# Reordering the first three steps of a fused attention and ternary feed-forward block

### What is the reference?

```python
n = layernorm(x)
q, k, v = split(einsum('bse,ehd->bshd', n, w_qkv), 3)
probs = softmax(causal_mask(q @ k.T / sqrt(64)))
x = x + einsum('bshd,hde->bse', probs @ v, w_out)
h = layernorm(layernorm(x)) * ln1_g + ln1_b
h = gelu(h @ ternary(w1).T + b1)                       # 512 wide
h = layernorm(h) * ln2_g + ln2_b
out = x + h @ ternary(w2).T + b2
# ternary(w) = clip(round(w * s), -1, 1) / s,  s = 1 / mean(abs(w))
```

### What was edited?

The instructions stay the same in kind and number; their order changes on four engines, and two PSUM banks and three waits follow from it. ScalarE copies the first pair's q and k ahead of the high part of v's first half, and takes up the last w_qkv piece (`v_high(1)`, `w_high(2)`) after the first exponentials instead of ahead of them. VectorE does the first pair's low part ahead of `v_low(0)`, the second pair's after the first mask pass, `q_low(2)` one step later, and its copies of v in steps 2 and 3 instead of 1 and 2. GpSimd does `k_low(2)` after the first `normalise`, and each `join_qk` two steps later. TensorE makes one v product in each of steps 0 to 3, directly behind the scores.

```diff
--- before.py
+++ after.py
@@ -138,7 +138,7 @@
         ps_q = [(bank[6] if p % 2 else bank[4])[:, 0:S] for p in range(PAIRS)]
         ps_k = [bank[2][:, 0:S] if p == 0 else (bank[6] if p % 2 else bank[4])[:, S:] for p in range(PAIRS)]
         ps_xT = [bank[5][:, 0:P], bank[3][:, 0:P]]
-        ps_v = [bank[n] for n in (3, 5, 7, 3)]
+        ps_v = [bank[n] for n in (3, 5, 7, 7)]
         ps_out = [bank[{STEPS - 2: 6, STEPS - 1: 4}.get(s, 5)][:, 0:P] for s in range(STEPS)]
         ps_x1 = [bank[7][:, 0:P], bank[3][:, 0:P]]
         ps_hT = [bank[7][:, P:2 * P], bank[5][:, 0:P]]
@@ -222,7 +222,6 @@
 
         T_LAG, PV_LAG, X1_LAG = 2, 3, 4
         QK_AHEAD = 2
-        JOIN_AHEAD = 2
         ABS_SLOTS = [3, 4]
         SCALE_SLOT = 5
         END_STEPS = 1
@@ -322,15 +321,14 @@
 
             k_low(0)
             k_low(1)
-            v_low(1)
-            k_low(2)
-
-            for p in range(JOIN_AHEAD):
-                join_qk(p)
             for s in range(STEPS - END_STEPS):
+                if s == 0:
+                    v_low(1)
                 normalise(s)
-                if s + JOIN_AHEAD < PAIRS:
-                    join_qk(s + JOIN_AHEAD)
+                if s == 0:
+                    k_low(2)
+                if s < PAIRS:
+                    join_qk(s)
                 if s == PAIRS - 1:
                     w2_gains()
                 if s == PAIRS + 1:
@@ -394,13 +392,11 @@
 
             w_high(0)
             w_high(1)
+            qk_high(0)
             v_high(0)
-            qk_high(0)
-            v_high(1)
             qk_high(1)
-            w_high(2)
             for i in range(STEPS):
-                if i + QK_AHEAD < PAIRS:
+                if 1 <= i < PAIRS - QK_AHEAD:
                     qk_high(i + QK_AHEAD)
                 exponential(i, 0)
                 if T_LAG <= i < STEPS - 1:
@@ -408,6 +404,10 @@
                 exponential(i, 1)
                 if i == STEPS - 1:
                     probsT_copy(i - T_LAG)
+                if i == 0:
+                    qk_high(QK_AHEAD)
+                    v_high(1)
+                    w_high(2)
                 if i < QT:
                     v_copy(i)
             for s in range(STEPS - T_LAG, STEPS):
@@ -615,22 +615,23 @@
                 nc.vector.scalar_tensor_tensor(out=y[:, f], in0=ps_down[f], scalar=r3[:, f:f + 1],
                                                in1=x_bias[:, f], op0=ALU.mult, op1=ALU.add).then_inc(y_ready, 1)
 
+            qk_low(0)
             v_low(0)
-            qk_low(0)
-            qk_low(1)
             dve.wait_ge(consts, 2)
             for i in range(STEPS):
                 mask_and_max(i)
                 if i == 0:
-                    q_low(2)
+                    qk_low(1)
                 else:
                     invert(i - 1)
+                if i == 1:
+                    q_low(2)
                 if i in ABS_SLOTS:
                     weight_sum(ABS_SLOTS.index(i))
                 if i + QK_AHEAD < PAIRS:
                     qk_low(i + QK_AHEAD)
-                if 1 <= i <= QT:
-                    v_copy(i + 1)
+                if QT <= i < 2 * QT:
+                    v_copy(i)
                 if i == SCALE_SLOT:
                     weight_means()
                 if i >= PV_LAG:
@@ -699,7 +700,7 @@
                 kt, half = V_STEPS[j]
                 pe.wait_ge(v_w_lo, half + 1)
                 if j == 2 * QT - 1:
-                    pe.wait_ge(v_ready[0], 1)
+                    pe.wait_ge(v_ready[1], 1)
                 rows, pairs = slice(kt * P, (kt + 1) * P), slice(half * HALF, (half + 1) * HALF)
                 nc.tensor.matmul(ps_v[j][:], xT_hi[:, rows], w_hi[:, pairs, 2], start=True, stop=False)
                 nc.tensor.matmul(ps_v[j][:], xT_lo[:, rows], w_hi[:, pairs, 2], start=False, stop=False)
@@ -726,7 +727,7 @@
                 if s < STEPS - END_STEPS:
                     pe.wait_ge(probs_ready, s + 1)
                 if s == 1:
-                    pe.wait_ge(v_ready[1], QT)
+                    pe.wait_ge(v_ready[0], 1)
                 if s >= STEPS - 2:
                     pe.wait_ge(scores_masked, 2 * STEPS - 2)
                 elif s >= 2:
@@ -760,7 +761,7 @@
 
                 t = QT - 1 - f
                 if f == 0:
-                    pe.wait_ge(v_ready[1], 1)
+                    pe.wait_ge(v_ready[1], QT)
                 else:
                     pe.wait_ge(probsT_ready, key_tiles(PAIRS))
                 nc.tensor.matmul(ps_x1[f], ident[:], x_sb[:, t], start=True, stop=False)
@@ -832,13 +833,12 @@
             project_first_qk()
             keep_warm(WARM[2])
             project_qk(1)
-            project_v(0)
             for i in range(STEPS):
                 scores(i)
+                if i < 2 * QT:
+                    project_v(i)
                 if i + QK_AHEAD < PAIRS:
                     project_qk(i + QK_AHEAD)
-                if i < 2 * QT - 1:
-                    project_v(i + 1)
                 if i >= X1_LAG:
                     project_out(i - X1_LAG)
                 if i >= PV_LAG:
```

### Where does the old version spend its time?

One profiled execution on the slowest core, in us unless ns is written; L12 is line 12 of the kernel. 1 busy time (PEld: TensorE's weight loads), 2 busy tenths in 40 slices (PEclk: granted clock), 3 DMA queues, 4 the chain that ended last, 5 costly groups with the idle time before them and its releaser, 6 DMA issues.

```text
span 60.5 us, 1253 instructions; the slowest of 8 cores (59.7 to 60.5 us)
## 1 busy us (share of the span) xinstructions
PE 52.6 (87%) x408; PEld 41.0 (68%) x408; DVE 42.7 (71%) x166; ACT 36.6 (61%) x117; POOL 30.4 (50%) x46
## 2 busy tenths in 40 slices
PE   0999978997789999999998997699999999699900
PEld 0999865666477869697775764466666768589900
DVE  0056448279997989559899999998577877563620
ACT  4302084499787797676875490987677966516100
POOL 5925014089988594738292477487465400303030
PEclk9999999999999999999999999999999999999999
DMA  0599999830000000000000000000000000000101
GB/s 0 141 140 226 319 344 268 276 144 11 0 0 0 0 16 0 5 0 0 0 0 0 11 0 0 0 0 0 0 0 0 0 11 0 0 0 0 41 2 43
DMA packets 1429, 3.02 MB, mean 50 GB/s; under 512 B 144, under 2 KB 912, under 8 KB 1424
## 3 DMA queue, kind: packets, MB, share of 16 engines
q1 hardware_dynamic: 1424, 2.96, 17.3%
HBM read 2.83 MB, written 0.13 MB: 49 GB/s over the span
## 4 chain that ended last, share of the span: by engine, by line
PE 46%; DVE 22%; DMA 15%; issue 5%; ACT 2%; SPq 2%; POOLq 1%; POOL 1%; DVEq 0%
DMA w_sb<-w_qkv 15%; PE bank L754 10%; PE bank L722 8%; PE bank L740 8%; PE bank L775 7%; DVE probs L472 5%; DVE tern L543 4%; DVE clipped L538 3%; PE bank L694 3%; DVE w_lo L436 3%; DVE rounded L533 2%; PE bank L802 2%; PE bank L695 2%; PE bank L696 2%; PE bank L810 2%
## 5 line engine op out<-in xcount | busy, mean ns | idle before, releaser
L290 POOL TENSOR_TENSOR probs<-probs,inv_total 128x512 f32<-128x512 f32 (+1 forms) x15 | 12.7, 845 | 11.4 <-DVE inv_total L479 11.4
L378 ACT ACTIVATE probs<-probs,neg_max 128x256 f32<-128x256 f32 (+1 forms) x32 | 14.6, 457 | 3.5 <-DVE neg_max L472 3.4
L472 DVE CUSTOM_DVE_ANT_0 probs<-bank,mask 128x256 f32<-128x256 f32 (+1 forms) x32 | 10.1, 350 | 1.6 <-PE bank L722 1.5
L386 ACT COPY probsT<-bank 128x256 f32<-128x256 f32 x24 | 8.0, 371 | 4.0 <-PE bank L740 3.9
L754 PE MATMUL bank<-probsT,v_sb 128*64 128x128 f32 x96 | 8.6, 288 | 0.0
L740 PE MATMUL bank<-ident,probs 128*128 128x128 f32 x48 | 8.4, 287 | 0.0
L775 PE MATMUL bank<-wo_sb,outT 128*128 128x128 f32 x32 | 7.0, 307 | 1.0 <-DVE outT L499 1.0
L824 PE MATMUL bank<-ident 128*128 128x128 f32 x32 | 6.2, 369 | 1.4 <-POOL ident L258 1.4
L824 PEld LDWEIGHTS bank<-ident 128*128 128x128 f32 x32 | 5.9, 281 | 1.4 <-POOL ident L258 1.4
L740 PEld LDWEIGHTS bank<-ident,probs 128*128 128x128 f32 x48 | 5.2, 142 | 2.2 <-issue 1.9
L463 DVE TENSOR_TENSOR qk_lo<-bank,qk_hi 128x512 fp32r<-128x512 f32 x7 | 4.8, 686 | 2.6 <-ACT qk_hi L366 2.5
(11 more groups left out here) (102 smaller groups left out, 103.6 us busy)
## 6 DMA issues: line engine op xcount, KB each, us to landing
w_sb<-w_qkv SPq DMA_DIRECT2D x1, 768.0 KB, 9.1
w_sb<-w_qkv SPq DMA_DIRECT2D x1, 576.0 KB, 6.0
wo_sb<-w_out SPq DMA_DIRECT2D x1, 512.0 KB, 10.3
wf_sb<-w_ffn SPq DMA_DIRECT2D x1, 512.0 KB, 11.1
w_sb<-w_qkv SPq DMA_DIRECT2D x1, 192.0 KB, 3.1
x_sb<-x SPq DMA_DIRECT2D x1, 128.0 KB, 2.4
out<-y SPq DMA_DIRECT2D x2, 64.0 KB, 1.7
col_sb<-columns SPq DMA_DIRECT2D x1, 71.0 KB, 10.4
```

The lines of the kernel that those rows point to most:

```text
L290: nc.gpsimd.tensor_tensor(p_, p_, inv_total[:, s].unsqueeze(2).to_broadcast([P, 2, keys(s)]), ALU.mult).then_inc(probs_ready, 1)
L378: nc.scalar.activation(p_, p_, ACT.Exp, bias=neg_max[:, s, h:h + 1], scale=-1.0, accum_out=total[:, s, h:h + 1]).then_inc(exp_done, 1)
L386: nc.scalar.copy(probsT[:, s, cols], ps_T[s][:, cols]).then_inc(probsT_ready, 1)
L472: nc.vector.tensor_tensor_reduce(out=probs[:, s, h, 0:k], in0=ps_score[s][h][:, 0:k], in1=mask[:, 2 * P - k:], scale=1.0, scalar=MASKED, o ...
```

### How long did it take before?

| | |
|---|---|
| time, median of 3 runs | 62.86 us (62.26 to 63.37) |
| profiled execution | 62.38 us, of which the slowest core's span 60.5 us (cores 59.7 to 60.5) |
| PE (TensorE) busy | 52.6 us, 87% |
| DVE (VectorE) busy | 42.7 us, 71% |
| ACT (ScalarE) busy | 36.6 us, 61% |
| POOL (GpSimd) busy | 30.4 us, 50% |
| chain that ended last | PE 46%, DVE 22%, DMA 15%, issue 5% |

### What happened to the run time?

Slower: a run takes 5.3% more time than it did.

The changed kernel took 66.94 us (median of four, 65.84 to 68.26) beside 62.66 us (62.26 to 63.37) for the kernel before. The ratio, 1.053 with a 95% interval of 1.041 to 1.065, is that of the fast executions, two at 65.84 us beside 62.26 to 62.86 us; the two others, at 68.04 and 68.26 us, fell in a slower state with granted clocks down to 0.923. The change makes the kernel slower by 5%. The profiled execution took 65.84 us, the span of its slowest core was 64.0 us.

What follows compares the result with a forecast made beforehand. The prediction took ScalarE's order of work as the bound up to the third step, and VectorE from 30 to 38 us. A gain of 0.9 less 0.3 us, net 0.6, took 62.86 to about 62.2 us, range 61.3 to 63.2.

Steps and rivals of the forecast that it cites:

- Up to the third step the kernel is bound by ScalarE's order of work: Up to the third step: ScalarE waits 1.62 us for the last w_qkv piece although the first scores are being made.
- The first scores are masked near 11.0 us instead of 13.12, the second exponentials start near 15.8: First steps: scores follow the second pair's projection directly; the second exponentials start about 0.6 us sooner than 16.40.
- The two terms given for the second: ScalarE, 11.37 to 16.40 us: the second pair's copy (0.59) moves into the former wait, and idle 0.21 goes.
- `k_low(2)` ends at 17.2 us, so the fifth pair's copy starts 0.8 us sooner: GpSimd: from v_high(1) near 13.6, then 1.29, 1.04 and about 1.3 us; ScalarE's copy starts near 17.6, not 18.42.
- strongest way to the other side: GpSimd's row ends after 18.5 us, joins slow three ternary passes by 0.5 each: near 64.2; slower by over 2%, 0.07.
- A v product fewer in step 2 helps TensorE; VectorE has one copy more in step 3: Steps 2 and 3: TensorE is helped, VectorE takes one more copy; 0.9 us of gain is carried to 30 us.
- The joins give back 0.3 us in the ternary steps: From 30 to 38 us, where VectorE sets the pace: the last two pairs' joins move in, charged 0.3 us.

### Why was the prediction wrong?

It forecast 62.2 us, a gain of 0.6 us; the changed kernel came out 5.3% slower. The main cause: the last w_qkv piece, taken up after the first exponentials, and the new order on GpSimd and VectorE make TensorE wait twice in steps 2 and 3, 1.18 us for `k_low(2)` (the low part of the last piece's k weights, made on GpSimd) and 1.10 us for a PSUM bank that VectorE has to copy out, in a stretch, behind the third scores, where TensorE had not waited on any core; and these two waits together bring its granted clock down to about half on four of eight cores of the profile, for another 1.4 us. With both waits filled by matmuls whose result is not used, every core of the profiled execution kept its clock and the ratio fell from 1.053 to 1.033; with both instructions moved ahead again (`k_low(2)` ahead of the first normalise, the v copy ahead of the subtraction) it fell to 1.015.

The cores get their second w_qkv piece at different times, so below the end of a core is also counted from the start of ScalarE's work on that piece: 51.35 us on cores of the kernel before that waited for nothing later, 54.05 us in the changed kernel at full clock, 55.5 us with the fall of the clock, 52.5 us at full clock with both instructions moved ahead.

Point by point:

- *Up to the third step the kernel is bound by ScalarE's order of work, with a wait of 1.62 us for the last w_qkv piece.* This step failed as a statement on the kernel: it was read on the one core whose profile page is printed, the slowest by 0.2 us. There ScalarE waited for that piece, and TensorE twice for the masks (0.53 and 0.60 us). On three of the eight cores (60.1, 60.3 and 59.7 us, beside 60.5) ScalarE did not wait for it, and TensorE worked 5.92 to 6.00 of the 6 us from 11 to 17 and all of the time from there to 29.5 us. In that stretch TensorE was the limit on these cores, so an earlier mask could gain nothing there, and the slowest core could have gained about 0.2 us before one of them set the time. That the first scores came 0.9 us sooner after the second piece is for 0.7 us one v product that TensorE now does behind them instead of ahead. This is read from the traces; no run tests it by itself.
- *The first scores are masked near 11.0 us instead of 13.12, the second exponentials start near 15.8.* About right as times, and somewhat less for the mask: it came at 11.92 on a core whose second piece was 0.75 us later, and the second exponentials at 15.84 on a core with an early piece. (The two terms given for the second, 0.59 and 0.21 us, add up to 15.6.) Counted from the second piece, the first scores came after 2.63 us instead of 3.51, and the second exponentials after 7.9 us: 8.6 before on the core that was read, but 7.7 on a core that had not waited for the last piece, so there nothing was won.
- *`k_low(2)` ends at 17.2 us, so the fifth pair's copy starts 0.8 us sooner.* This step failed in size. GpSimd's row of `v_low(1)`, first normalise and `k_low(2)` ended at 17.99 us on a core with an early second piece and at 18.55 on the slowest; the copy started at 19.25 instead of 18.42, so 0.8 us later. Of this 0.75 us is the second piece, which came later on this core; counted from that piece the copy came after 10.7 us on both slowest cores, a gain of nothing, and after 9.4 us on a core of the kernel before that had not waited for the last piece. Two terms were short: `v_high(1)` ended at 14.49 where 13.6 was forecast (0.75 of it the late piece), and the first normalise took 1.48 instead of 1.04 us, beside VectorE's `q_low(2)`; with `k_low(2)` moved ahead it was `k_low(2)` that ran beside `q_low(2)` and took 1.76 instead of 1.26 us, and the normalise took 1.04. With this move alone the two waits of TensorE shrank to 0.24 and 0.50 us, and a core at full clock ended 1.0 us sooner. The prediction named a row ending after 18.5 us as its strongest way to the other side, and priced it, with three slowed ternary passes beside it, at 64.2 us; its own terms (1.3 us for the row, three times 0.5 in place of 0.3) add up to 64.8.
- *A v product fewer in step 2 helps TensorE; VectorE has one copy more in step 3.* This is the step that failed outright. The last v product was moved to bank 7, which VectorE empties behind the fifth pair's subtraction (`qk_low`), which waits for ScalarE's copy, which waits for the projection that waited for `k_low(2)`. The prediction counted the copy's time and not what stands ahead of it. With only this copy moved ahead of the subtraction, the wait of 1.10 us was gone, a core at full clock ended 1.15 us sooner, and no clock fell in step 3.
- *The joins give back 0.3 us in the ternary steps.* Right in kind: the stretch took 8.44 instead of 8.27 us, 0.17 us more. The second rounding took 0.94 instead of 0.47 us beside a join, and the last ternary pass 0.83 instead of 1.14. The Trainium skill, "GPSIMD Engine Reference", section 1 (Specifications), says that GpSimd's interfaces to SBUF are shared with VectorE, and that it contends with VectorE instructions in a two-port mode or with two SBUF inputs; the trace fits in both directions, with the rounding here and with the normalise of 1.48 us beside `q_low(2)`, which reads two.
- *The clock.* The prediction did not speak of it, and so put it at nothing, as the profile before had it at full throughout; it cost 1.4 us. In the changed kernel TensorE idled 1.18 us, worked about 1.6 us, idled 1.10 us, and then ran at 0.55 for 3.7 us on the slowest core: 18 matmuls, where a core at full clock did 34. A wait of 1.18 us alone (with the v copy moved ahead), or three of 0.24, 0.38 and 0.50 us (with `k_low(2)` moved ahead), brought no such fall on any of the eight cores, and with both waits filled none fell there either. Of the seven cores that had kept their full clock up to these two waits, three kept it through them; what decides this is not explained. The Trainium skill, "TensorE: Matmul & The Clock Gate", section "HAM oscillation — how this bites in real kernels", says that waits for data between groups of matmuls can put TensorE back to the half rate, so that the next group runs slow; the trace agrees on those four cores, with 0.21 us instead of 0.12 for a matmul of 256 columns after the waits.

What stays open: with both moved ahead a core at full clock still ended 1.15 us later, counted from the second piece, than a core of the kernel before that had not waited for the last piece (and 0.2 us sooner than the one that the prediction read). Its first scores were 0.9 us earlier, its third 0.8 us earlier, and its fifth 1.0 us later. From the third to the fifth scores it took 7.0 instead of 5.2 us: 0.7 of this is the v product done there instead of ahead, and most of the rest lies at two waits that are left, 0.24 us for `k_low(2)` and 0.38 us for the first normalise, at the end of a row that GpSimd begins after 4.05 us of waiting for `v_high(1)`. Putting the v products back as well made this worse, not better (53.0 instead of 52.5 us from the second piece to the end), as the third product then waited 1.01 us for weights of the last piece. Both point to ScalarE's late start on that piece (13.2 to 14.8 us in the changed kernel, 10.4 to 11.4 in the kernel before), but the late start was not undone by itself, so this is argued and not shown.

### What carries over to other kernels?

Before reordering the other engines, look on every core whether the engine that does most of the work waits at all: a wait read on the slowest core alone was no limit on three others that took nearly as long. When work is moved behind another piece of work, follow what waits for it to the third and fourth engine before counting the gain: here 0.9 us won at the first scores, most of it a product put behind them, became 2.7 us lost at the end, 1.15 of them because a copy out of a PSUM bank stood behind an unrelated instruction in VectorE's list. A bank that is used again needs the price of its release, which is the place of the copy in its engine's order rather than the copy's own time. And where TensorE sets the pace, two waits of a microsecond close together can cost more than their sum; read the granted clock of each core, not of the slowest alone.

### What did the runs show of the hardware?

A fall of the granted clock in step 3 cost about 1.4 to 1.5 us: a core ended 54.05 us after the second piece at full clock and 55.5 with the fall. An early one, at 11 to 15 us, behind idle stretches of 1.0 to 1.3 and 0.3 us, cost 0.7 to 1.3 us: 55.3 instead of 54.05 us in the changed kernel, 54.2 instead of 52.9 with the v copy moved ahead, 53.5 instead of 52.5 with both instructions moved, 53.7 instead of 53.0 with the v products put back. Other cores kept their clock behind a stretch as long (1.47 us with the v products put back). Which cores fall differs between executions of the same program, and the time follows the slowest of eight, so a fall on one core sets it (with both instructions moved ahead, 62.1 us beside 60.0 to 61.3). Five matmuls of 128 columns instead of one in the wait for the second piece, with both instructions moved ahead, brought the median time to 63.06 us, from 63.88 with one; all 32 cores of four executions then showed clocks of 0.994 or more.
